# Two attention layers and a mixture of experts on one core: an order of small work at three places of the run

## The chip, the core and the metric

One Trainium2 chip, of which the kernel uses one core. The metric is the device time of one launch in microseconds (us). TensorE, VectorE, ScalarE and GpSimd compute; SyncE (SP) issues nearly all DMAs. In the rows of the profile TensorE is PE (PEld: its weight loads), VectorE is DVE, ScalarE is ACT, GpSimd is POOL, and SPq is SP's queue of DMA issues.

## What is computed

For each of 8 batches of 512 rows with 256 columns, with six vectors per batch made from a small input c:

```python
h = layernorm(x) * (1 + ca) + sa
x = x + ga * attention(h)              # 16 heads of width 16, causal, float32
h = layernorm(x) * (1 + cb) + sb
x = x + gb * ffn(h)
# ffn: layernorm with gain and bias, attention with 32 heads of width 8
# and no mask, o = att @ wo + x, then for every 256 rows one expert:
# y = gelu(o @ w1[e] + b1[e]) @ w2[e] + b2[e]
# mod = silu(c) @ wmod gives sa, ca, ga, sb, cb, gb; the gates ga and gb
# keep their sign and get a magnitude of at least 0.25
```

## The kernel before, in words

Attention a=0 is the causal one with 16 heads, a=1 the wide one with 32. A **step** (b, a, s) handles four heads and one block of 128 queries or keys. It appears twice: as `maxima` (scores by rows, of which VectorE takes the maximum of each row, L1535, L1804, L1807) and, seven or eight steps later, as `scores` and `values` (transposed scores, exponentials on ScalarE into `probs`, L1340, and the product with v, L1579). When the four steps of a group of four heads are through `maxima`, their row maxima are turned (`max_rows`, VectorE and GpSimd), stored to DRAM (`store_max`, L1080) and loaded from there as three extra rows of `q_stack` (`load_max`, L1090); the `scores` of that group wait for this load.

q and k of one batch come from `qk`: TensorE projects one half of one tile (L1496), ScalarE takes the bf16 top (L1290), VectorE subtracts it from the bank (L1790, into `rest`), GpSimd splits the rest (L1160, L1162), SP stores three parts to DRAM (L990). `stacks` loads them back as q_stack and k_stack (L876, for the first unit of batch 0 L887), a unit of eight heads at a time.

Beside the steps runs **side work**: norms (`layernorm`, nine pieces: two of statistics, one that joins them, three of a first guess, GpSimd's Newton steps, two that scale, L1754), transposes of normed rows (`to_features`, L1471, drained with scale and shift by VectorE into `act_T`, L1776), `qk`, `v`, the output products, and the experts: `expert_in` with `gelu` in one **cluster** of eight products in a row (`place_cluster`), `expert_out` in quarters. All this is placed by hand: `place` and `place_units` give an item a slot, four to a step (`place_units` writes step 15, slot 1 as 151), and the list that results, the plan, is walked by each of the five engines in the same order. So an engine's queue order is the plan's order, and an item's waits hold everything behind it on that engine, SP's queue included.

The run has 384 steps: 48 early ones (the causal attention of batches 0 to 2, section "before" of `sections`), then passes of 48 steps (`place_pass`: the wide attention of batch n with the causal one of batch n + 2 and the experts of batch n - 1 beside them), and at the end `place_tail`, 64 steps: the wide attentions of batch 6 (steps 0 to 31) and batch 7 (steps 32 to 63), beside them the experts of batches 5 and 6 and batch 7's norms and projections. Maxima run eight steps ahead, so they end with step 55. The experts of batch 7 follow after step 63.

Ahead of the early steps stands the prologue. Its last part on VectorE (L1910 to L1933): copies of turned weights, then the gates from the products with wmod (`gates`, L1914 to L1929, four rows that SP stores as `mod_rows`), then the section "second": batch 1's scaling, its two transposed tiles, and four of its eight `qk` subtractions. On TensorE (L1699 to L1704) "second" is walked (`v` of batch 0, the two transposes, four `qk`), then six products with zeros (`zero_products(GAP_PRODUCTS)`), then it waits for the gates (`mod_rows_made`) and enters the early steps. Banks `side`, `scores0`, `scores2` take turns in these items (`EARLY_BANKS`). `idle_products` are three products with zeros into the bank `out`.

`blanks` stores zeros to DRAM for slices of q that hold none (two DMAs of 256 KB each, L1104); `ffn_loads` loads the four weights of the wide attention (256 KB each) and the gain and bias of its norm (L1109 to L1112); `ffn_weights` copies two of these in another order on VectorE.

## Time and profile before

| | us |
|---|---|
| median of 3 runs | 1494.91 |
| their range | 1493.57 to 1497.73 |
| the profiled execution | 1497.91 |
| its span, first to last instruction | 1496.2 |
| TensorE busy | 1401.9 (94%) |
| VectorE busy | 1130.8 (76%) |
| ScalarE busy | 1003.1 (67%) |
| GpSimd busy | 488.1 (33%) |

Busy shares are means over stages with different limits. A row of a timeline is: start, duration, engine, line, operation, out<-in, count, and in brackets how long the engine was idle before it and which engine and tile ended that. A row of the table by stretches is: stretch, its length, busy time of PE, PEld, DVE, ACT, POOL with the number of instructions, the granted TensorE clock (1.00 is 2.4 GHz, 0.50 is 1.2 GHz), the busy share of the DMA engines, and GB/s moved.

### The profile page before, as it was taken

The numbers are of one execution on the slowest core, as the hardware profiler recorded it, in microseconds if no ns is written. First come the engines' busy times: TensorE is split into PE (matmuls) and PEld (weight loads), VectorE is DVE, ScalarE is ACT, GpSimd is POOL, SyncE is SP. The second block draws the span as 40 slices with busy tenths as digits, with TensorE's granted clock in tenths as the row PEclk, the third lists the DMA queues.
The fourth block names the chain that finished last, engine by engine and source line by source line (L and its number), as shares of the span: only waits on it lengthen the run. The fifth ranks groups of instructions, "written<-read, shape, count | busy, mean of one in ns | idle before, by whom it ended". The sixth has DMA issues, their size and how long they took to land.

```text
span 1496.2 us, 29811 instructions
## 1 busy us (share of the span) xinstructions
PE 1401.9 (94%) x9581; PEld 595.2 (40%) x9585; DVE 1130.8 (76%) x2858; ACT 1003.1 (67%) x2086; POOL 488.1 (33%) x1242
## 2 busy tenths in 40 slices
PE   8888898998999999999999999999999989998988
PEld 5433343332434344433434334343344324342437
DVE  6687789988686878778687886868876787767621
ACT  4254666887677676767767676776767766777772
POOL 3344554332331533224341433415332133302100
PEclk9999999999999999999999999999999999999999
DMA  7776544555382655547365453835646342524330
GB/s 223 186 177 177 121 131 141 161 147 113 109 216 79 175 119 157 147 122 192 95 177 137 142 138 108 214 100 155 138 111 180 106 100 70 170 82 130 113 105 15
DMA packets 193888, 204.97 MB, mean 137 GB/s; under 512 B 58433, under 2 KB 143745, under 8 KB 193737
## 3 DMA queue, kind: packets, MB, share of 16 engines
q1 hardware_dynamic: 189960, 200.53, 50.1%
q10 hardware_dynamic: 3776, 2.53, 0.6%
q8 instruction: 82, 1.34, 0.4%
q14 instruction: 70, 0.57, 0.1%
HBM read 123.99 MB, written 79.02 MB: 136 GB/s over the span
## 4 chain that ended last, share of the span: by engine, by line
PE 68%; DVE 10%; ACT 7%; DMA 5%; SPq 4%; issue 4%; POOL 1%; DVEq 0%; ACTq 0%; POOLq 0%
PE bank_out L1579 16%; PE bank_scores L1557 12%; PE bank_max L1535 9%; PE bank_side L1676 7%; PE bank_side L1496 6%; DVE max_column L1807 4%; PE bank_max L1656 3%; PE bank_side L1509 3%; ACT probs L1340 3%; DMA max_rows<-max_parts 2%; PE bank_side L1656 2%; DVE bank_max L1804 2%; PE bank_scores L1656 2%; PE bank_side L1629 2%; PE bank_side L1617 2%
## 5 line engine op out<-in xcount | busy, mean ns | idle before, releaser
L1340 ACT ACTIVATE probs<-bank_scores 128x512 f32<-128x512 f32 (+3 forms) x1536 | 753.2, 544 | 285.9 <-PE bank_scores L1557 280.2
L1807 DVE TENSOR_REDUCE max_column<-bank_max 128x1 f32<-128x512 f32 x1024 | 653.8, 683 | 98.2 <-PE bank_max L1535 93.7
L1579 PE MATMUL bank_out<-probs,v_tile 128*9 128x512 f32 (+4 forms) x3072 | 362.4, 544 | 5.2 <-ACT out_raw L1355 1.6
L1557 PE MATMUL bank_scores<-q_stack,k_stack 64*128 64x512 bf16 (+3 forms) x2048 | 314.3, 344 | 38.6 <-ACT probs L1340 28.5
L1535 PE MATMUL bank_max<-k_stack,q_stack 64*128 64x512 bf16 (+3 forms) x2048 | 308.6, 337 | 25.5 <-DVE max_column L1807 10.8
L1804 DVE CUSTOM_DVE_ANT_0 bank_max<-bank_max,causal 128x384 f32<-128x384 f32 (+3 forms) x512 | 242.0, 515 | 108.0 <-PE bank_max L1535 104.9
L1557 PEld LDWEIGHTS bank_scores<-q_stack,k_stack 64*128 64x128 bf16 x2048 | 81.1, 93 | 426.7 <-issue 410.8
L1174 POOL CAST max_parts<-max_row 128x32 bf16<-128x32 f32 x96 | 22.4, 233 | 400.6 <-DVE max_row L1820 399.8
L1535 PEld LDWEIGHTS bank_max<-k_stack,q_stack 64*128 64x128 bf16 x2048 | 101.9, 94 | 96.9 <-issue 61.7
L1676 PE MATMUL bank_side<-w_out,hidden_T 128*128 128x256 f32 x448 | 126.6, 405 | 0.0
L1192 POOL TENSOR_SCALAR_AFFINE_SELECT probs<-probs 128x512 f32<-128x512 f32 x128 | 81.6, 638 | 70.5 <-ACT probs L1340 69.7
L1579 PEld LDWEIGHTS bank_out<-probs,v_tile 128*9 128x9 f32 (+1 forms) x3072 | 47.5, 90 | 129.7 <-issue 93.4
L1676 PEld LDWEIGHTS bank_side<-w_out,hidden_T 128*128 128x128 f32 x448 | 75.9, 189 | 46.6 <-issue 39.7
L1804 DVE DVE_READ_ACCUMULATOR2_ANT max_column<- 128x1 f32 x512 | 72.6, 142 | 0.0
L1496 PE MATMUL bank_side<-act_T,wk 128*128 128x256 f32 x240 | 69.4, 412 | 3.1 <-DVE rest L1790 2.5
L1496 PE MATMUL bank_side<-act_T,wq 128*128 128x256 f32 x240 | 67.4, 403 | 4.4 <-DVE rest L1790 3.9
L1509 PE MATMUL bank_side<-wv,act_T 128*128 128x256 f32 x244 | 69.7, 408 | 0.5
L1355 ACT ACTIVATE out_raw<-bank_out 128x512 f32<-128x512 f32 x96 | 58.1, 605 | 1.3 <-PE bank_out L1579 1.2
L1160 POOL CAST partsk<-rest 128x256 bf16<-128x256 f32 x60 | 23.8, 396 | 94.7 <-DVE rest L1790 94.4
L1656 PE MATMUL bank_max<-expert_xT,w_in 128*128 128x256 f32 x240 | 54.2, 379 | 0.0
L1509 PEld LDWEIGHTS bank_side<-wv,act_T 128*128 128x128 f32 x244 | 41.9, 191 | 28.4 <-issue 13.8
L1290 ACT ACTIVATE partsk<-bank_side 128x256 bf16<-128x256 f32 x60 | 23.0, 384 | 43.5 <-PE bank_side L1496 43.5
(157 smaller groups left out, 1371.3 us busy)
## 6 DMA issues: line engine op xcount, KB each, us to landing
q_stack<-q_parts SPq DMA_DIRECT2D x124, 256.0 KB, 4.5
k_stack<-k_parts SPq DMA_DIRECT2D x124, 192.0 KB, 6.1
out_raw<-out_raw SPq DMA_DIRECT2D x74, 256.0 KB, 2.6
w_in<-in_L_ffn_w_dram SPq DMA_DIRECT2D x15, 1024.0 KB, 5.1
w_out<-in_L_ffn_w_dram SPq DMA_DIRECT2D x15, 1024.0 KB, 7.6
q_parts<-partsq SPq DMA_DIRECT2D x32, 384.0 KB, 2.6
k_parts<-partsk SPq DMA_DIRECT2D x32, 384.0 KB, 3.0
q_parts<-partsq SPq DMA_DIRECT2D x32, 256.0 KB, 3.1
```

Source lines behind the costliest of these rows:

```text
L1192: pool.affine_select(out=tile, in_=tile, compare_op=ALU.is_ge, fill=0.0, base=0, pattern=[[0, GROUP], [1, P]], channel_multiplier=-1).then ...
L1340: nc.scalar.activation(probs[s % 2][:, head_at(k), q0:S], region[bank][:, q0:S], ACT.Exp, scale=float(WIDTH[a]) ** -0.5).then_inc(drained[ ...
L1355: nc.scalar.activation(out_raw[:, g % 2, :], outb[:, :], ACT.Copy).then_inc(drained["out"], 1)
L1496: ins = pe.matmul(region[bank][:, 0:S // 2], w_qkv[a][t][:, cc, oc * P:(oc + 1) * P], act_T[:, cc, cols], start=(cc == 0), stop=(cc == C - 1))
L1509: ins = pe.matmul(region[bank][:, 0:D], act_T[:, cc, t * P:(t + 1) * P], w_qkv[a][2][:, cc, :], start=(cc == 0), stop=(cc == C - 1))
L1535: ins = pe.matmul(region[to][:, 0:keys], q_stack[buf][rows, at, qt * P:(qt + 1) * P], k_stack[buf][rows, at, 0:keys], start=(i == 0), stop ...
L1557: ins = pe.matmul(region[to][:, q0:S], k_stack[buf][rows, at, kt * P:(kt + 1) * P], q_stack[buf][rows, at, q0:S], start=(i == 0), stop=last)
L1579: ins = pe.matmul(outb[32 * k:32 * k + WIDTH[a] + 1, q0:S], v_tile[a][:, kt, g * GROUP + k, :], probs[s % 2][:, k, q0:S], start=(kt == 0), ...
L1656: ins = pe.matmul(region[bank][:, k * EXP_TOK:(k + 1) * EXP_TOK], w_in_of(b, j)[:, cc, ft * P:(ft + 1) * P], expert_xT[:, cc, j * EXP_TOK: ...
L1676: ins = pe.matmul(region[bank][:, 0:D], hidden_T[:, ft, k * P:(k + 1) * P], w_out_of(b, j)[:, ft, :], start=(ft == 0), stop=(ft == FT - 1))
L1804: v.tensor_tensor_reduce(region[bank][:, 0:keys], region[bank][:, 0:keys], causal[:, S - keys:S], 1.0, -3e38, ALU.add, ALU.max, dst).then_ ...
L1807: v.tensor_reduce(dst, region[bank], AX_X, ALU.max).then_inc(drained[bank], 1)
```

## The change

Three places change. In the prologue VectorE walks batch 1's scaling and transposed tiles ahead of the gates and its four subtractions after them; TensorE's six products with zeros behind "second" become three between the transposes and the projections. In the early section, batch 0's weights for the wide attention (`ffn_loads`) move from slot 32 to 56, their copy (`ffn_weights`) from 63 to 83, and the blanks of the wide attention from slots 44 and 46 to 54 and 88; the loads of maxima of the groups concerned stand at slots 37, 53, 69 and 85. In `place_tail` batch 7's norms, transposes and projections, batch 5's and 6's experts and their loads and stores get other slots; the attention steps themselves and the hops of their maxima keep theirs. Nothing is added to or taken from what is computed.

```diff
-FIRST_PRODUCTS, GAP_PRODUCTS, STEP_PRODUCTS = 18, 6, 3
+FIRST_PRODUCTS, STEP_PRODUCTS = 18, 3
...
 def place_tail(plan, first):   # b = 7, n = 6, e = 5
...
-    place_units(plan, first, (33, 41, 43, 51), out_items(b))
+    place_units(plan, first, (33, 41, 43, 53), out_items(b))
...
-    place_units(plan, first, (53, 61), in_pieces("ffn_sum", e, 0))
-    place_units(plan, first, (63, 71), in_pieces("ffn_sum", e, 1))
+    place_units(plan, first, (51, 61, 61, 61, 61, 61, 61, 73, 81), layernorm_items(b, 1))
+    place_units(plan, first, (63, 73), in_pieces("ffn_sum", e, 0))
+    place_units(plan, first, (83, 91), in_pieces("ffn_sum", e, 1))
+    place_units(plan, first, (82, 91), [("ffn_input", b, 0), ("ffn_input", b, 1)])
+    place_cluster(plan, first, 93, e, 0, layernorm_items(b, 2)[:2])
+    place_units(plan, first, (101, 101, 101, 101, 101, 121, 123), layernorm_items(b, 2)[2:])
+    place_expert_out(plan, first, (101, 103, 113, 123), e, 0, 0)
+    place_units(plan, first, (132, 252, 253), [("load_expert_in", e, 1), ("store_y", e, 0), ("load_expert_out", e, 1)])
+    place_units(plan, first, (133, 141), features_items(b, 2))
+    place_units(plan, first, (143, 151, 153, 163, 173, 183, 193, 203), qk_items(1, b))
+    place_units(plan, first, (11, 93, 193, 251, 333, 411),
+                [("stacks", n, 4), ("stacks", n, 5), *(("stacks", b, u) for u in UNITS[1])])
+    place_expert_out(plan, first, (213, 223, 233, 243), e, 0, 1)
...
-    place_units(plan, first, (61, 61), layernorm_items(b, 1)[:2])
-    place_cluster(plan, first, 73, e, 0, norm_under(b, 1))
-    place_units(plan, first, (83, 91), [("ffn_input", b, 0), ("ffn_input", b, 1)])
-    place_expert_out(plan, first, (81, 83, 93, 103), e, 0, 0)
-    place_units(plan, first, (103, 111, 113, 113, 113, 113, 113, 133, 141), layernorm_items(b, 2))
-    place_expert_out(plan, first, (113, 123, 133, 143), e, 0, 1)
-    place_units(plan, first, (93, 152, 153), [("load_expert_in", e, 1), ("store_y", e, 0), ("load_expert_out", e, 1)])
-    place_units(plan, first, (151, 153), features_items(b, 2))
-    place_units(plan, first, (11, 93, 211, 251, 333, 411),
-                [("stacks", n, 4), ("stacks", n, 5), *(("stacks", n + 1, u) for u in UNITS[1])])
-    place_units(plan, first, (161, 163, 173, 183, 193, 203, 213, 223), qk_items(1, n + 1))
-    place_units(plan, first, (231, 251), features_items(n + 1, 1))
-    place_units(plan, first, (233, 241, 243, 253), v_items(1, n + 1))
-    place_cluster(plan, first, 263, n - 1, 1)
-    place_expert_out(plan, first, (271, 273, 283, 293), n - 1, 1, 0)
-    place_expert_out(plan, first, (303, 313, 323, 333), n - 1, 1, 1)
-    place_units(plan, first, (342, 351, 352), [("store_y", n - 1, 1), ("load_gate", n + 1), ("load_expert_out", n, 0)])
+    place_units(plan, first, (253, 263, 273, 283), v_items(1, b))
+    place_units(plan, first, (291, 293), features_items(b, 1))
+    place_cluster(plan, first, 303, e, 1)
+    place_expert_out(plan, first, (311, 313, 323, 333), e, 1, 0)
+    place_expert_out(plan, first, (343, 353, 363, 373), e, 1, 1)
+    place_units(plan, first, (382, 391, 401), [("store_y", e, 1), ("load_gate", b), ("load_expert_out", n, 0)])
...
-    place_cluster(plan, first, 523, n, 1)
+    place_cluster(plan, first, 533, n, 1)
...
-    place_expert_out(plan, first, (531, 533, 543, 553), n, 1, 0)
-    place_expert_out(plan, first, (563, 573, 583, 593), n, 1, 1)
+    place_expert_out(plan, first, (541, 543, 553, 563), n, 1, 0)
+    place_expert_out(plan, first, (573, 583, 593, 603), n, 1, 1)
...
-    place_units(plan, first, (521, 522), [("load_last_in", n + 1), ("load_last_out", n + 1)])
+    place_units(plan, first, (591, 601), [("load_last_in", n + 1), ("load_last_out", n + 1)])
...
 def sections():
...
-    second = [*v_items(0, 0), ("stacks", 0, 0), *norm_1[NEWTON_PIECE + 1:], *features_items(1, 0), *qk_items(0, 1)[:4]]
+    second = [*v_items(0, 0), ("stacks", 0, 0), *norm_1[NEWTON_PIECE + 1:], *features_items(1, 0), ("idle_products", 0, 102), *qk_items(0, 1)[:4]]
...
-    place(beside, 32, [("ffn_loads", 0)])
-    place(beside, 63, [("ffn_weights", 0)])
-    place_at(beside, (44, 46), [("blanks", 1, 0), ("blanks", 1, 1)])
+    place(beside, 56, [("ffn_loads", 0)])
+    place(beside, 83, [("ffn_weights", 0)])
+    place_at(beside, (54, 88), [("blanks", 1, 0), ("blanks", 1, 1)])
...
-            zero_products(GAP_PRODUCTS)
...
+            walk(dve, {"layernorm": layernorm, "to_features": to_features}, ("second",))
             dve.wait_ge(pro_filled, 8)
             gates = ((0, region["max1"][0:BATCHES, 0:D]), (1, region["max1"][0:BATCHES, D:2 * D]))
...
-            walk(dve, {"layernorm": layernorm, "to_features": to_features, "qk": qk}, ("second",))
+            walk(dve, {"qk": qk}, ("second",))
```

## Rows read from the trace of the kernel before

**Rows 1.** Table by stretches: prologue, early section, passes, tail (columns above).

```profile
0.00:43.66 43.66, 36.54 (x159) 24.28 (x161) 26.79 (x74) 17.31 (x28) 16.88 (x53) 0.92 0.76 221
43.66:228.80 185.14, 161.18 (x1411) 69.16 (x1412) 146.54 (x538) 94.56 (x245) 86.53 (x212) 0.99 0.61 153
228.80:1209.70 980.90, 940.95 (x6486) 384.18 (x6486) 784.96 (x1927) 701.77 (x1453) 334.19 (x848) 1.00 0.53 142
1209.70:1456.20 246.50, 228.80 (x1366) 89.42 (x1365) 167.22 (x309) 179.99 (x340) 50.47 (x130) 0.99 0.39 111
```

**Rows 2.** Table by stretches: the first and the last of three at 1.2 GHz.

```profile
35.03:41.86 6.83, 6.17 (x15) 4.94 (x16) 1.67 (x4) 1.15 (x3) 2.13 (x4) 0.50 0.90 204
...
1304.79:1308.20 3.41, 3.41 (x12) 1.21 (x12) 1.41 (x3) 0.00 (x0) 0.91 (x4) 0.50 0.23 73
```

**Rows 3.** Timeline of DVE, 26 to 44 us (columns above).

```profile
27.88 0.41 DVE L1917 TENSOR_SCALAR hidden_T<-bank_max 8x256 f32<-8x256 f32 x1 [1.64 <-PE bank_max L1695]
...
31.89 1.36 DVE L1754 TENSOR_SCALAR normed<-x_in,mean_var,rstd 128x256 f32<-128x256 f32 x4
...
38.19 0.43 DVE L1790 TENSOR_TENSOR rest<-bank_scores,partsq 128x256 f32<-128x256 f32 x1 [2.60 <-ACT partsq L1290]
```

**Rows 4.** Timeline of PE, 26 to 44 us.

```profile
33.39 0.63 PE L1471 MATMUL bank_scores<-ident,normed 128*128 128x128 f32 x4 [1.78 <-DVE normed L1754]
...
35.69 3.75 PE L1496 MATMUL bank_scores<-act_T,wq 128*128 128x256 f32 x8 [1.23 <-DVE act_T L1776]
...
43.66 0.29 PE L1535 MATMUL bank_max<-k_stack,q_stack 64*128 64x128 bf16 x4
```

**Rows 5.** Tile `root`, 20 to 30 us: count, min/median/max ns, first and last start.

```profile
L903 POOL TENSOR_TENSOR rstd<-root,rstd x3: 198/198/200, 26.5 to 28.8; 128x4 f32<-128x4 f32 x3
```

**Rows 6.** Timeline of SP's DMA issues, 40 to 66 us.

```profile
46.93 2.58 SPq L876 DMA_DIRECT2D q_stack<-q_parts  x4
...
61.93 0.58 SPq L1090 DMA_DIRECT2D q_stack<-max_rows  x2
```

**Rows 7.** Table by stretches: the first maxima; a stretch with blanks in the queue.

```profile
43.66:64.20 20.54, 18.21 (x105) 8.39 (x106) 14.57 (x61) 2.99 (x8) 5.94 (x14) 1.00 0.90 229
...
111.20:117.70 6.50, 4.93 (x47) 1.83 (x45) 5.96 (x20) 2.15 (x8) 3.40 (x6) 1.00 0.88 292
```

**Rows 8.** Timeline of PE: scores of batch 1's first and second group begin.

```profile
119.85 0.61 PE L1557 MATMUL bank_scores<-q_stack,k_stack 64*128 64x512 bf16 x4 [3.72 <-DMA q_stack<-max_rows]
...
136.16 0.61 PE L1557 MATMUL bank_scores<-q_stack,k_stack 64*128 64x512 bf16 x4
```

**Rows 9.** Timeline of POOL, 100 to 128 us: the last split of batch 1's first maxima.

```profile
105.55 0.24 POOL L1181 TENSOR_TENSOR max_parts<-max_row,max_parts 128x32 bf16<-128x32 f32 x1
```

**Rows 10.** Timeline of SP's DMA issues, 92 to 140 us.

```profile
94.93 0.48 SPq L1109 DMA_DIRECT2D w_out<-in_L_ffn_wq_dram  x1
...
97.50 0.47 SPq L1112 DMA_DIRECT2D lnb_T<-in_L_ffn_ln_b_dram  x1
...
107.74 3.35 SPq L1104 DMA_DIRECT2D q_parts<-x_res  x2
111.19 2.98 SPq L1080 DMA_DIRECT2D max_rows<-max_parts  x3
117.97 0.59 SPq L1090 DMA_DIRECT2D q_stack<-max_rows  x2
...
127.66 0.57 SPq L1090 DMA_DIRECT2D q_stack<-max_rows  x2
```

**Rows 11.** Table by stretches: tail step 30 with one piece, step 38 without.

```profile
1334.43:1337.54 3.11, 3.11 (x22) 1.02 (x20) 2.73 (x5) 2.17 (x4) 0.00 (x0) 1.00 0.52 133
...
1359.04:1361.82 2.78, 2.22 (x18) 0.48 (x16) 2.54 (x5) 2.17 (x5) 0.00 (x0) 1.00 0.71 225
```

**Rows 12.** Timeline of SP's DMA issues, 1290 to 1304 us: batch 7's first stacks.

```profile
1297.47 1.28 SPq L876 DMA_DIRECT2D q_stack<-q_parts  x2
```

**Rows 13.** Timeline of PE, 1300 to 1306 us: batch 7's first wide maxima.

```profile
1304.39 0.39 PE L1535 MATMUL bank_max<-k_stack,q_stack 64*128 64x512 bf16 x2 [1.77 <-DMA k_stack<-k_parts]
```

More of the change, by code:

```diff
@@ L399, in place_tail @@
-    place_units(plan, first, (293,), [("load_expert_in", n, 0)])
-    place_expert_out(plan, first, (271, 273, 283, 293), n - 1, 1, 0)
-    place_units(plan, first, (323,), [("keep_v", n + 1)])
-    place_expert_out(plan, first, (303, 313, 323, 333), n - 1, 1, 1)
-    place_units(plan, first, (342, 351, 352), [("store_y", n - 1, 1), ("load_gate", n + 1), ("load_expert_out", n, 0)])
+    place_units(plan, first, (51, 61, 61, 61, 61, 61, 61, 73, 81), layernorm_items(b, 1))
+    place_units(plan, first, (63, 73), in_pieces("ffn_sum", e, 0))
@@ L404, in place_tail @@
+    place_cluster(plan, first, 303, e, 1)
+    place_units(plan, first, (333,), [("load_expert_in", n, 0)])
+    place_units(plan, first, (323,), [("keep_v", b)])
+    place_expert_out(plan, first, (311, 313, 323, 333), e, 1, 0)
+    place_expert_out(plan, first, (343, 353, 363, 373), e, 1, 1)
+    place_units(plan, first, (382, 391, 401), [("store_y", e, 1), ("load_gate", b), ("load_expert_out", n, 0)])
     place_units(plan, first, (413, 421), in_pieces("ffn_sum", n, 0))
     place_units(plan, first, (423, 431), in_pieces("ffn_sum", n, 1))
-    place_units(plan, first, (442, 433, 433), [("keep_x", n + 1), ("bias_columns", n), ("bias_part", n + 1, 0)])
+    place_units(plan, first, (442, 433, 433), [("keep_x", b), ("bias_columns", n), ("bias_part", b, 0)])
@@ L407, in place_tail @@
     place_cluster(plan, first, 433, n, 0)
-    place_units(plan, first, (451,), [("load_expert_in", n, 1)])
+    place_units(plan, first, (463,), [("load_expert_in", n, 1)])
     place_expert_out(plan, first, (441, 443, 453, 463), n, 0, 0)
@@ L411, in place_tail @@
     place_units(plan, first, (512, 513), [("store_y", n, 0), ("load_expert_out", n, 1)])
-    place_cluster(plan, first, 523, n, 1)
-    place_units(plan, first, (551,), [("load_expert_in", n + 1, 0)])
-    place_expert_out(plan, first, (531, 533, 543, 553), n, 1, 0)
-    place_expert_out(plan, first, (563, 573, 583, 593), n, 1, 1)
-    place_units(plan, first, (571, 602, 603), [("bias_columns", n + 1), ("store_y", n, 1), ("load_expert_out", n + 1, 0)])
+    place_cluster(plan, first, 533, n, 1)
+    place_units(plan, first, (561,), [("load_expert_in", b, 0)])
+    place_expert_out(plan, first, (541, 543, 553, 563), n, 1, 0)
+    place_expert_out(plan, first, (573, 583, 593, 603), n, 1, 1)
+    place_units(plan, first, (581, 612, 613), [("bias_columns", b), ("store_y", n, 1), ("load_expert_out", b, 0)])
     place_units(plan, first, (511, 533, 533, 561, 583), heads_items(n + 1, 1, 0))
-    place_units(plan, first, (521, 522), [("load_last_in", n + 1), ("load_last_out", n + 1)])
+    place_units(plan, first, (591, 601), [("load_last_in", n + 1), ("load_last_out", n + 1)])
     place_units(plan, first, (613, 623), [("ffn_sum", n + 1, 0, 0), ("ffn_sum", n + 1, 1, 0)])
@@ L1699, in _ @@
             zero_products(1)
-            walk(pe, {"v": v, "to_features": to_features_noted, "qk": qk}, ("second",), in_pieces=True)
-            zero_products(GAP_PRODUCTS)
+            walk(pe, {"v": v, "to_features": to_features_noted, "qk": qk, "idle_products": idle_products}, ("second",), in_pieces=True)
             pe.wait_ge(pro_drained, 9)
```

## The prediction, made before the change was run

> **What bounds the kernel now.** I read the busy times of the engines by stage first, because TensorE carries the kernel and the change touches only three stages of it [rows 1]. The reader is to see that in the middle passes (228.80 to 1209.70 us) TensorE is busy 940.95 of 980.90 us, 96%, and that the idle time sits at the ends: 43.66 - 36.54 = 7.1 us in the prologue, 185.14 - 161.18 = 24.0 us in the early section, 246.50 - 228.80 = 17.7 us in the tail. Second I read the granted clock. Three stretches of these stages run at 1.2 instead of 2.4 GHz, 6.83 us in the prologue, 3.41 us in the early section, 3.41 us in the tail (first and last of the three are shown) [rows 2]. Each came just after one of the idle gaps that are read below, and in each TensorE does half of the work that it does at 2.4 GHz. Third, for each stage, the timeline of the engine that ends its longest gap. All times are of one profiled execution, 1497.91 us with a span of 1496.2 us; that is 3.0 us above the median of the three runs, 1494.91 us. I make the sum against 1497.91 and take the same absolute gain off the median.
>
> **Part 1, the norm of batch 1 ahead of the gates.** Before, VectorE starts the gates at 27.88 us and scales batch 1's norm only at 31.89 us, so the gates cost 31.89 - 27.88 = 4.0 us [rows 3]. TensorE has nothing for 1.78 us, transposes at 33.39 us, is idle again for 1.23 us and projects from 35.69 us, at 1.2 GHz until 41.86; the first maxima start at 43.66 us [rows 2, 4]. After, VectorE does the norm as soon as GpSimd's last Newton step is there, 28.8 + 0.2 = 29.0 us [rows 5]; scaling takes 1.36 us [rows 3], to 30.4 us. TensorE is free at 33.39 - 1.78 = 31.6 us [rows 4], so the norm has left its path. The transposes keep their place relative to the projections (35.69 - 33.39 = 2.3 us), which gives 33.9 us for the first projection, 1.8 us sooner. Now the gates stand between act_T and the first subtraction: 33.9 + 4.0 = 37.9 us. Queued behind them on VectorE are the four subtractions, and the fourth projection waits for the first of these, because it reuses that bank (three banks take turns). 37.9 us, 0.4 for the subtraction [rows 3] and 0.9 for the projection (two took 3.75 us at 1.2 GHz, so 0.94 each at 2.4) [rows 4] make 39.2 us for the first maxima: 4.5 us sooner if the clock holds.
>
> How much of that stays is set by the SP queue. GpSimd's splits follow the subtractions, and those run one after another behind the gates, so the store of k, the next stack loads (the first four at 46.93 us) and, in the queue behind them, the landing of the first store of maxima move about as the first projection does, by 1.8 us and not by 4.5 [rows 6]. In this stretch the DMA engines are busy 0.90 of the time [rows 7], so the queue and not TensorE paces the first load of maxima at 61.93 us, and the scores wait for that load. TensorE then waits some 2 us before its first scores, which may again cost clock. Ends: 0 (the gap and a new 3.41 us at 1.2 GHz eat the 1.8) and 4.5 us (the queue has slack). I take **2.0**, near the low row. The three idle products between transposes and projections lie in that 2.3 us gap and cost nothing; the six that go away stood on the path, but the queue covers them.
>
> **Part 2, blanks and weights behind the loads of maxima.** I call the store of a group's maxima to DRAM and their load back into q_stack a hop. TensorE waits 3.72 us at 119.85 us for the hop of batch 1's first group [rows 8], its longest gap after the start. GpSimd had the maxima ready at 105.55 + 0.24 = 105.8 us [rows 9], but SP issued their store at 111.19 us [rows 10]: 5.4 us late. What stands in front on SP is visible there: six weight loads from 94.93 to 97.97 us (3.0 us) and two pairs of blank stores, the second of which holds SP for 3.35 us at 107.74. The change moves all of these behind this load of maxima. SP then has the store out at 106 to 107 us, some 4 to 5 us sooner, with about 2 MB out of its way, so that the load should land near 114 us. The scores are due at 119.85 - 3.72 = 116.1 us; the 2 us between are what is left if something else is late next, and that would be the store's landing. Gain: 3.72 and half of the 3.41 us at 1.2 GHz that followed, 5.4 us.
>
> Against it: one blank pair (0.5 MB) and the weights (1 MB) now stand in front of the next hop, whose load was issued at 127.66 us while its scores came at 136.16 us [rows 8, 10], 8.5 us of cover, 6.6 after a landing of 119.85 - 117.97 = 1.9 us. The cover shrinks by 1.7 us (the clock that is won) to about 4.8, and grows by what the queue in front of it is shorter (the store of k no longer waits for the late load, at most 5 us). 1.5 MB take 5.1 us at 292 GB/s or 6.6 us at 229 GB/s [rows 7]. So the new wait lies between 0 and 1.8 us, or 5.4 us if the queue in front is no shorter and the clock drops once more. I take 0.4: **5.0** for part 2, ends 0 and 5.4. The Trainium skill ("DMA: Bandwidth & Descriptors", Queues, rings and completion order) says that each DMA engine consumes the descriptors of one queue in ring order, which speaks against this part: bytes that are moved back stand in front of somebody else. By that page's table of measured bandwidth, 6.15 us for 1 MB, my estimate for 1.5 MB would be 9.2 us, the gain of this part about 2.6 us less, and the sum 1485 instead of 1482. The second blank pair goes behind the hop after that and meets an idle stretch; the copies of the weights on VectorE move by five steps, at the same cost, and what needs them comes twelve steps later.
>
> **Part 3, the last two attentions.** A step is one block of keys for four heads. A step with one piece of side work (a projection tile, a quarter of an expert's output) takes 3.11 us with TensorE full; one without takes 2.78 us with TensorE busy 2.22, since the exponentials on ScalarE then set the pace [rows 11]. So a piece that leaves a step with two and enters an empty one saves 0.56 us. Counting pieces in the two plans, among the 56 steps that still have maxima: before, steps 0, 1, 34 to 40 and 51 are empty, ten; after, 0, 1, 38 to 40, 51 and 52, seven. 3 x 0.56 = 1.7 us. One more piece moves from these to step 60, where no maxima run and TensorE has room: 3.11 - 2.22 = 0.9. Together 2.5 us. Second, batch 7's projections run two steps sooner, and its first stacks are planned for step 19 instead of 21. Before, they were issued at 1297.47 us [rows 12] and TensorE waited 1.77 us for them at 1304.39 us [rows 13]; two steps are 6.2 us, so the wait goes, and with it half of the 3.41 us at 1.2 GHz behind it: 3.5 us. What is late next there is the bank that VectorE empties, as in every step. Third, batch 7's two transposes no longer fall into the step in which ScalarE also copies ffn_xT; that is a gain of at most one or two gaps of the size of 0.56, and I put 0.5. Against it: seven pieces of batch 7's first norm ran beside an expert's matrix products, where VectorE was idle; now they run in ordinary steps, in which VectorE is busy 2.73 of 3.11 us [rows 11]. Their scaling alone is 1.36 us, the statistics as much again at most, and four steps have 4 x 0.38 = 1.5 us to spare: the cost is 0 to 2.7 us, and I take 0.8, about the overhang of 2.7 over 1.5. Loads of the last expert's weights move from step 52 to 59 and 60; they stand in front of the load of the other expert's w_out, which is then issued near step 61; the rest of the attention, the last sums and that expert's whole first layer lie before its use. I cost that at nothing, and at 4.4 us (1 MB at 229 GB/s) if this cover is gone. SP also waits for batch 5's output at step 25 instead of 15; queued behind it are the load of w_out, first used at step 31, and the store of maxima of step 28. Sum 2.5 + 3.5 + 0.5 - 0.8 = **5.7**; ends 2.5 + 3.5 - 2.7 = 3.3 and 2.5 + 3.5 + 1.1 = 7.1.
>
> **Sum.** 2.0 + 5.0 + 5.7 = 12.7 us: 1497.9 - 12.7 = 1485.2 in the profiled execution, **1482** against the median. With all low ends 3.3, with all high ends 17.0: 1478 to 1492.
>
> **Rivals.** (a) The hop only moves: the weights make the next load of maxima late by what the first was. For it speak the 0.90 of DMA share earlier and the ring order; against it the 8.5 us of cover. It gives 1482 + 5 = 1487. (b) The tail gives back what the empty steps win: VectorE falls behind by the whole 2.7 us of the norm, and the stacks come as late as before: 2.5 - 2.7 = -0.2, so 1482 + 5.9 = 1488. For it speaks VectorE's small slack, against it the two steps of lead. (c) Both, 1493, which is no change. (d) **Slower**: with the six products gone and TensorE waiting for the gates, the clock falls in the prologue and stays at 1.2 GHz through the stage of the first maxima and beyond. TensorE has 18.21 us of work in the 20.54 us from 43.66 [rows 7]; at 1.2 GHz that is 36.4 us, 15.9 more than the stage took; a second such stretch at the section's share of work (161.18 of 185.14 us, 0.87) adds 2 x 0.87 x 20.54 - 20.54 = 15.2, and 1482 + 31 = 1513. The point from which it decides is 2 x 12.7 = 25 us at the low clock: less than that only eats into the gain. Against it speak the rows: in that stage TensorE idles in short gaps and the granted clock is 1.00, and in the step without side work it idles a fifth of the time at 1.00 as well [rows 7, 11]. The Trainium skill ("TensorE: Matmul & The Clock Gate", A second HAM failure mode) describes just this, short idle gaps between groups of matrix products that make the clock go back and forth; the rows named do not show it.
>
> **How the numbers follow.** Forecast 0.60 (own range 1478 to 1487), (a) 0.16, (b) 0.12, (c) 0.07, (d) 0.05. The range takes in (a) and (b) and a little of (c), and on the low side 1.5 us for the scatter of the median: 1476 to 1491. About 0.3%, 4.5 us, is what a measurement of this kernel tells from no change. Faster by more: 0.60 + most of (a) and (b), 0.25 = 0.85; slower: (d), 0.04 without the part of it that ends within 0.3%; the rest, 0.11, is the same.
>
> **What would show it.** Right: first projection of batch 1 near 34 us at clock 1.00, the first scores about 2 us sooner; no gap over 1.5 us before the scores of batch 1's first group, no stretch at 1.2 GHz there; no wait for k_stack at the start of batch 7's wide maxima; fewer gaps of 0.56 us before scores in steps 34 to 37. Wrong: a gap at the scores of batch 1's second group (a), gaps behind max_column in the tail's steps 5 to 9 (b), a stretch at 0.50 longer than 7 us after 35 us (d).

## The result and the profile after

After: 1489.54 us in the median of 19 runs (1484.71 to 1494.84); before, on the same chip, 1496.31 us (19 runs). The ratio is 0.996, 95% interval 0.995 to 0.997, that is 6.8 us faster. The forecast was 12.7 us: the sign and the range held, the size was about twice what came.

The profiled execution of after took 1488.8 us, its span is 1487.1 us. The table by stretches of after, with the boundaries of [rows 1] (first maxima, end of the early section, start of the tail, end of step 63), and behind it the stretches at 1.2 GHz, to hold against [rows 2]:

```profile
0.00:39.01 39.01, 32.85 (x154) 21.81 (x157) 26.07 (x73) 16.93 (x27) 14.37 (x48) 1.00 0.75 224
39.01:230.40 191.39, 165.46 (x1411) 69.50 (x1412) 146.29 (x539) 94.94 (x246) 88.52 (x217) 0.96 0.61 153
230.40:1208.50 978.10, 940.90 (x6486) 384.02 (x6486) 784.51 (x1927) 701.78 (x1453) 334.15 (x848) 1.00 0.53 142
1208.50:1447.90 239.40, 226.05 (x1366) 88.67 (x1364) 166.49 (x309) 179.70 (x340) 50.87 (x130) 1.00 0.40 114
...
62.18:65.59 3.41, 3.40 (x18) 0.48 (x12) 2.04 (x7) 2.17 (x4) 0.40 (x1) 0.50 0.29 103
69.01:72.42 3.41, 3.41 (x21) 0.67 (x20) 1.22 (x5) 0.73 (x2) 0.52 (x1) 0.50 0.31 81
147.51:154.34 6.83, 6.21 (x36) 2.69 (x36) 1.90 (x11) 2.88 (x6) 1.83 (x6) 0.50 0.28 85
```

The prologue is 4.65 us shorter (39.01 for 43.66), but the early section, where part 2 was meant to win 5.0 us, is 6.25 us longer (191.39 for 185.14). Its granted clock fell from 0.99 to 0.96: 13.65 us of it ran at 1.2 GHz, where before it was 3.41. The passes took 2.8 us less without an edit of their own; why is not shown, and part of it is scatter, since the kernel with the prologue alone, whose passes and tail are those of before, took 1.7 us less than before between the same instructions. The tail is 7.1 us shorter, and nothing of it runs at 1.2 GHz any more.

Where the early section lost it, the timeline of PE in after shows: the first group of batch 1 no longer waits (3.72 us in [rows 8]); the third waits instead.

```profile
115.59 0.61 PE L1557 MATMUL bank_scores<-q_stack,k_stack 64*128 64x512 bf16 x4
...
148.12 1.03 PE L1557 MATMUL bank_scores<-q_stack,k_stack 64*128 64x512 bf16 x4 [4.16 <-DMA q_stack<-max_rows]
```

The timeline of SP's DMA issues in after, 100 to 148 us (columns as in [rows 10]); behind it the same of before, 120 to 146 us; and then, in after, GpSimd's last split of each group's maxima and of batch 2's k, which tell when the stores could have gone:

```profile
105.35 3.64 SPq L1080 DMA_DIRECT2D max_rows<-max_parts  x3
112.35 0.59 SPq L1090 DMA_DIRECT2D q_stack<-max_rows  x2
112.99 1.57 SPq L990 DMA_DIRECT2D k_parts<-partsk  x3
114.59 1.23 SPq L1104 DMA_DIRECT2D q_parts<-x_res  x2
115.87 0.60 SPq L1109 DMA_DIRECT2D w_out<-in_L_ffn_wq_dram  x1
...
119.98 0.47 SPq L1112 DMA_DIRECT2D lnb_T<-in_L_ffn_ln_b_dram  x1
...
123.06 2.42 SPq L1080 DMA_DIRECT2D max_rows<-max_parts  x3
127.89 0.57 SPq L1090 DMA_DIRECT2D q_stack<-max_rows  x2
128.51 1.57 SPq L990 DMA_DIRECT2D k_parts<-partsk  x3
133.91 2.57 SPq L876 DMA_DIRECT2D q_stack<-q_parts  x4
...
138.63 1.70 SPq L1080 DMA_DIRECT2D max_rows<-max_parts  x3
...
146.09 0.82 SPq L1090 DMA_DIRECT2D q_stack<-max_rows  x2
```

```profile
123.11 2.32 SPq L1080 DMA_DIRECT2D max_rows<-max_parts  x3
...
128.89 1.58 SPq L990 DMA_DIRECT2D k_parts<-partsk  x3
...
145.47 0.56 SPq L1090 DMA_DIRECT2D q_stack<-max_rows  x2
```

```profile
118.16 0.24 POOL L1181 TENSOR_TENSOR max_parts<-max_row,max_parts 128x32 bf16<-128x32 f32 x1
...
122.62 0.67 POOL L1162 TENSOR_TENSOR partsk<-rest,partsk 128x256 bf16<-128x256 f32 x1
...
132.96 0.25 POOL L1181 TENSOR_TENSOR max_parts<-max_row,max_parts 128x32 bf16<-128x32 f32 x1
```

The reader is to follow one delay down the queue. The first group's store goes out at 105.35 us, 5.8 us sooner than in [rows 10]: that is the win. Then SP issues a pair of blanks, at 114.59, and weights for 119.98 + 0.47 - 115.87 = 4.6 us. The second group's maxima are ready at 118.4 us and stored at 123.06, 4.7 late; its load, at 127.89, is no sooner than the 127.66 of [rows 10]. The store of batch 2's k stands behind that load: ready at 123.3, issued at 128.51, 5.2 late. Batch 2's stacks wait for the landing of that store, to 133.91; and the third group's maxima, ready at 133.2, wait behind the stacks to 138.63, and their load goes out at 146.09. So from 123 us on SP does everything when it did it before, to within 1.3 us, while TensorE is 5 us sooner. The second hop had cover for that; the third had not. How much of it ends as a wait differs between executions: the kernel with batch 7's first stacks two steps later, whose early section is that of after, waits 1.71 us at this place (its line stands there).

### The profile page after: what moved, and what is told of

The parts are those of the page before. It is cut to its first block, busy times and chain, and to the rows that moved or that the text cites. A ratio compares the mean times of both kernels' runs of the same rounds, so it can differ in the third digit from the quotient of the medians.

```text
span 1487.1 us, 29804 instructions
## 1 busy us (share of the span) xinstructions
PE 1398.3 (94%) x9578; PEld 590.9 (40%) x9582; DVE 1128.7 (76%) x2858; ACT 1002.8 (67%) x2086; POOL 487.9 (33%) x1242
## 4 chain that ended last, share of the span: by engine, by line
PE 74%; DVE 10%; ACT 7%; issue 3%; DMA 3%; SPq 2%; POOL 1%; DVEq 0%; ACTq 0%; POOLq 0%
PE bank_out L1579 18%; PE bank_scores L1557 13%; PE bank_max L1535 10%; PE bank_side L1496 7%; PE bank_side L1676 7%; PE bank_side L1509 4%; PE bank_max L1656 4%; DVE max_column L1806 3%; ACT probs L1340 3%; DVE bank_max L1803 2%; PE bank_side L1656 2%; PE bank_side L1617 2%; PE bank_scores L1656 2%; PE bank_side L1629 2%; DMA max_rows<-max_parts 2%
## 5 line engine op out<-in xcount | busy, mean ns | idle before, releaser
L1496 PEld LDWEIGHTS bank_side<-act_T,wq 128*128 128x128 f32 x240 | 40.8, 189 | 26.8 <-DVE rest L1789 11.1
```

The source lines that it names most:

```text
L1496: ins = pe.matmul(region[bank][:, 0:S // 2], w_qkv[a][t][:, cc, oc * P:(oc + 1) * P], act_T[:, cc, cols], start=(cc == 0), stop=(cc == C - 1))
```

## The experiments

Ratios are to the kernel before on the same chip, with the 95% interval in brackets. The first three do one part of the change alone; the others are edits of after.

**The prologue alone** (the parts of the diff in `second` and in VectorE's and TensorE's walks, with the tail and the early section of before).

> The kernel before with the change of the prologue alone. Theory A (parts add up; the norm ahead of the gates brings the first scores 2.6 us sooner, and two stretches of 3.41 us at 1.2 GHz behind TensorE's 2 us wait before them give 2.1 back): first scores near 61.6 us in the trace, granted clock 0.50 for some 7 us behind them, and all in all 0.5 us faster (0 to 1.5). Theory B (SP's queue keeps its absolute time from there on, so that a TensorE that is earlier only waits longer for the maxima of batch 1's first group): that gap grows from 3.72 us by what was won, and the end moves by 0.0. Theory C (the clock stays up and the 2.6 us are kept): 2.6 faster.

Measured: 0.9995 (0.9986 to 1.0004). In its trace the first scores come at 62.30 us, 1.9 us sooner than before (64.22). Behind them 6.83 us run at 1.2 GHz, from 67.99 us; the table by stretches shows a part of that, and step 7 begins 0.5 us later than before. At batch 1's first group SP issues the load at 118.01 us, where [rows 10] have it at 117.97, and TensorE waits 3.34 us:

```profile
119.96 1.03 PE L1557 MATMUL bank_scores<-q_stack,k_stack 64*128 64x512 bf16 x4 [3.34 <-DMA q_stack<-max_rows]
```

```profile
69.00:73.00 4.00, 3.78 (x23) 0.78 (x21) 1.65 (x7) 0.95 (x3) 0.47 (x1) 0.50 0.41 120
```

The part is worth nothing clear of noise by itself; C's 2.6 us is outside the interval. A and B both lie in it, and the trace has a piece of each: as A has it, the low clock behind the first scores took the gain back; as B has it, SP kept its time. But the wait at batch 1's first group did not grow, as B wanted; it is 0.4 us shorter than before.

**The early section alone** (the three lines on ffn_loads, ffn_weights and blanks).

> The kernel before with the change of the early section alone (weights and blanks behind the loads of maxima). Theory A (the wait has moved within SP's queue to batch 1's third group): the 3.72 us gap at the scores of the first group is gone (5 us won), a new gap of 4 us stands before the scores of the third group with a stretch at 1.2 GHz behind it, and the sum is between 0.9 us faster and 2.1 us slower. Theory B (the new gap comes from the other parts, not from this one): no such gap, 5 us faster.

Measured: 1.0009 (0.9999 to 1.0018), that is 1.3 us slower by the ratio. The trace has no gap at the first group and, in the timeline of PE, this one at the third, with 6.83 us at 1.2 GHz around it:

```profile
146.54 1.03 PE L1557 MATMUL bank_scores<-q_stack,k_stack 64*128 64x512 bf16 x4 [3.86 <-DMA q_stack<-max_rows]
```

Theory A: this part alone makes the new wait, and pays back all that it won.

**The tail alone** (`place_tail` of after).

> The kernel before with the change of the tail alone. Theory A (the tail's gain is its own): 7.1 us faster than before, nothing else moves, no wait for k_stack at batch 7's first wide maxima and no stretch at 1.2 GHz there. Theory B (the tail gains only together with the earlier parts): less than 4 us.

Measured: 0.995 (0.9937 to 0.9963), 7.5 us. The tail in its trace takes 239.0 us, as in after, and its first wide maxima of batch 7 follow without a wait. Theory A. The three ratios multiplied give 0.9954, the whole change gave 0.996: the parts add up, and the tail is all of the gain that is clear of noise.

**Batch 2's stacks behind the third hop.** Which place in SP's chain holds the third group?

```diff
-    place(beside, 72, [("stacks", 2, 0)])
+    place(beside, 86, [("stacks", 2, 0)])
```

> The kernel after, with the stack loads of batch 2's first unit (eight DMAs, 1.75 MB) placed behind the load of the maxima of batch 1's third group instead of in front of their store. Theory A (these loads, which wait for the landing of the store of k, hold that group's store and load on SP): the gap of 4.16 us before the scores of the third group goes to under 1 us, the stretch at 1.2 GHz behind it goes too, 4 to 7 us faster than the kernel after, that is 11 to 14 us faster than before. Theory B (the weights' bytes in front hold everything on SP and in the rings): the gap stays at 3 us or more. Theory C (the wait goes to the next place): the first maxima of batch 2 wait for their stacks by 3 to 5 us, and the end moves by less than 2 us against the kernel after.

Measured: 0.9956 (0.9942 to 0.997), the same as after. The scores of the third group now start on time, but the next instruction on PE's timeline waits as long as they did, for the other transfer; SP issued the third group's load at 136.90 us and the stacks at 137.59:

```profile
144.51 0.60 PE L1557 MATMUL bank_scores<-q_stack,k_stack 64*128 64x512 bf16 x4
148.94 0.39 PE L1535 MATMUL bank_max<-k_stack,q_stack 64*128 64x128 bf16 x4 [3.82 <-DMA k_stack<-k_parts]
```

Theory C. With this order the stacks are held by the hop instead of the hop by the stacks, and one wait is exchanged for another. Whether something further ahead makes both late is not shown by this run; the next one asks that.

**The weights behind the third hop.**

```diff
-    place(beside, 56, [("ffn_loads", 0)])
-    place(beside, 83, [("ffn_weights", 0)])
+    place(beside, 90, [("ffn_loads", 0)])
+    place(beside, 111, [("ffn_weights", 0)])
```

> The kernel after, with the six loads of ffn_loads at slot 90, behind the load of the maxima of batch 1's third group, instead of at slot 56 (their copy on VectorE at slot 111 instead of 83). Moving batch 2's stacks alone had only exchanged the wait for the maxima for a wait for k_stack, so the store of k in front of both is late. Theory A (the 4.6 us that SP spends on the weights at 115.9 to 120.5 us are what makes the stores of q, of maxima and of k of this stretch 4.4 to 5.2 us later than GpSimd had them ready): they go out about 4.5 us sooner, the gap of 4.16 us before the scores of the third group and the stretch at 1.2 GHz behind it go, and the time falls by 4 to 7 us against the kernel after. Theory B (the store of k is late because its projection is late, not because of SP): SP only waits longer, the gap stays at 3 us or more, no gain. Theory C (the wait goes one group further, to the fourth, as the weights now stand in front of that hop): a gap of 3 us or more there, and a gain under 2 us.

Measured: 0.9931 (0.9909 to 0.9952), 10.4 us faster than before. SP's timeline, to be held against that of after above, and PE's:

```profile
118.15 2.35 SPq L1080 DMA_DIRECT2D max_rows<-max_parts  x3
123.30 0.57 SPq L1090 DMA_DIRECT2D q_stack<-max_rows  x2
123.92 1.57 SPq L990 DMA_DIRECT2D k_parts<-partsk  x3
127.65 2.58 SPq L876 DMA_DIRECT2D q_stack<-q_parts  x4
...
132.64 1.71 SPq L1080 DMA_DIRECT2D max_rows<-max_parts  x3
140.83 0.80 SPq L1090 DMA_DIRECT2D q_stack<-max_rows  x2
```

```profile
142.84 0.61 PE L1557 MATMUL bank_scores<-q_stack,k_stack 64*128 64x512 bf16 x4 [0.22 <-DMA q_stack<-max_rows]
```

Every store and load of the chain went out 4.6 to 6.3 us sooner, and the gap of 4.16 us is 0.22. From the start of step 20 to that of step 26 this trace wins 6.9 us on that of after; in the medians the gain on after is about 4 us by the ratios. The edit moves the copies on VectorE too, and some 0.8 us of the 6.9 lie in steps 21 and 22, where after has its copies (134.17 us) and gaps behind max_column. Theory A; the fourth group, where theory C put the wait, has none.

**The weights in SP's idle time.** In the kernel above the weights' bytes and SP's time to issue them moved together. Slot 70 lies where SP waits for the landing of k anyway, but ahead of the stacks and of the third group's store.

```diff
-    place(beside, 56, [("ffn_loads", 0)])
-    place(beside, 83, [("ffn_weights", 0)])
+    place(beside, 70, [("ffn_loads", 0)])
+    place(beside, 103, [("ffn_weights", 0)])
```

> The kernel after with the weights at slot 70, behind the store of k of batch 2 and ahead of its stack loads, where SP waits some 3.8 us for the landing of that store anyway. It tells SP's time from the bytes. Theory A (only SP's time for issuing counts): as good as slot 90, no gap before the third group, 4 to 7 us faster than the kernel after. Theory B (the 1 MB stands in the rings ahead of the 1.75 MB of stacks and of the store of maxima behind them, and counts with 3.5 to 4.5 us): a gap of 1 to 4 us stays before the third group, and the gain is 0 to 4 us.

Measured: 0.9931 (0.9912 to 0.995), the same as at slot 90. The wait at the third group on PE's timeline, and the third group's store and load on SP's:

```profile
144.30 0.61 PE L1557 MATMUL bank_scores<-q_stack,k_stack 64*128 64x512 bf16 x4 [0.66 <-DMA q_stack<-max_rows]
```

```profile
134.95 1.71 SPq L1080 DMA_DIRECT2D max_rows<-max_parts  x3
142.54 0.56 SPq L1090 DMA_DIRECT2D q_stack<-max_rows  x2
```

From this store to its load pass 7.6 us, with 1 MB of weights issued ahead of the stacks. In the five traces that have the weights behind the hop it is 6.4 to 8.2 us (140.83 - 132.64 = 8.2 in the one above), so no delay by the megabyte shows here. Nor was SP's time quite free: the six DMAs took 3.3 us where SP waits 2.1 us in the kernel above, the stacks went out 1.6 us later and the third store 1.3 us behind its maxima. There was cover for that, and a wait of 0.66 us is left. So SP's time for issuing was the main price, as theory A has it. The prediction had weighed the other reading: by the Trainium skill ("DMA: Bandwidth & Descriptors", Queues, rings and completion order) the descriptors in one ring are consumed in order on each DMA engine, and the prediction took from it that bytes moved back delay what stands behind them. At this hop no run shows such a delay. At the second hop, where after has the weights directly in front, a small one can't be ruled out: from store to load pass 4.8 to 6.2 us in the five traces with the weights there and 4.3 to 5.2 in the nine without.

**Six products with zeros before the first scores.**

```diff
+    place(beside, 27, [("idle_products", 0, 27), ("idle_products", 0, 28)], 0)
```

> The kernel after, with six products with zeros (1.6 us) in front of the first scores, where TensorE waits 2.11 us for the first load of maxima. Theory A (the idle 2 us are what the two stretches at 1.2 GHz behind them come from): granted clock 1.00 from 62 to 73 us, the first values begin 2 us sooner, 1.5 to 2.5 us faster than the kernel after by step 20 of the run if nothing takes it back; if SP's queue keeps its time, the gap before batch 1's third group grows by the same 2 us and the end moves by 0. Theory B (the stretches come from the many short gaps behind max_column in that stage): the clock falls as before and nothing moves.

Measured: 0.9945 (0.9926 to 0.9964). The table by stretches, 61 to 73 us, first of this kernel, then of after:

```profile
61.00:73.00 12.00, 8.37 (x76) 2.41 (x74) 7.51 (x32) 5.32 (x12) 2.67 (x7) 1.00 0.24 71
```

```profile
61.00:73.00 12.00, 9.40 (x62) 2.37 (x64) 6.65 (x28) 5.03 (x12) 2.13 (x6) 0.72 0.28 84
```

At 1.00 TensorE is busy 8.37 us for 76 instructions, at 0.72 it is 9.40 us for 62. All six profiles with the new prologue and without these products have 3.41 to 6.83 us at 1.2 GHz behind the first scores, after a wait of 1.72 to 2.90 us; of the four with them, whose wait is 0.20 to 1.22 us, one has 3.41 us, and that is the one with the shortest wait. That the products keep the clock up is likely from this, not proven: the median is 2.2 us below that of after by the ratios, but the intervals overlap. The gap at the third group is still there, 3.04 us, since the weights stood at slot 56.

**Both**, weights at slot 90 and the six products.

> The kernel after with both edits, the weights at slot 90 and the six products with zeros. Theory A (both causes are separate, SP's queue in front of the third group and the clock behind the first scores): 6 to 9 us faster than the kernel after, 13 to 16 us faster than before, which is the size of the forecast. Theory B (what the filled clock wins is taken back at one of the hops, since SP paces them): no more than the weights alone give.

Measured: 0.9919 (0.9899 to 0.9938), 12.3 us faster than before: 1482.29 us, beside 1494.58 of the kernel before on that chip. This is a little under A's 13 us. The interval overlaps with that of the weights alone, so B, by which the products add nothing, is not ruled out.

**The copies of the weights five slots later.** In the trace of the kernel with both, VectorE copies the weights in the slot of a norm; this run has both and the copies moved.

```diff
-    place(beside, 111, [("ffn_weights", 0)])
+    place(beside, 116, [("ffn_weights", 0)])
```

> The kernel after with the weights at slot 90 and the six products with zeros, and the copies of the weights on VectorE at slot 116 instead of 111, where they stood in front of the seven pieces of a norm (the trace of that kernel has VectorE busy 4.62 of 5.00 us at 150 to 155, a gap of 1.40 us on TensorE behind max_column at 156.95 and a stretch of 3.41 us at 1.2 GHz behind it). Theory A (the copies' 1.05 us in the same slot as the norm made that gap): gap under 0.7 us, 1 to 3 us faster than with slot 111, 14 to 16 us faster than before. Theory B (the norm alone makes it): no change, 12 to 13 us faster than before.

Measured: 0.9918 (0.9902 to 0.9933). The gap behind max_column is 0.52 us in place of 1.40, and its trace wins 1.9 us on the other's between steps 28 and 31; this execution lost 1.3 us in another place, to a low clock at 67 us. In the median nothing shows. A holds for the gap, B for the time.

**The prologue of before with the later fixes** (tail of after, weights at slot 90, prologue of before).

> The kernel after with the weights at slot 90 (copies at 111) and with the prologue of before: gates ahead of the norm on VectorE, six products with zeros behind the projections, no products in front of the first scores. It measures what the prologue is worth when no late hop of batch 1 takes it back; beside it stand the same kernel with the new prologue (0.9931 of before, 10.4 us) and with the new prologue and the products in front of the first scores (0.9919, 12.3 us). Theory A (the first scores come 2 us sooner, and the clock behind them is lost unless the wait is filled): 2 to 3 us slower than with the new prologue and the fill, about as fast as with the new prologue alone (within 1 us). Theory B (the queue of SP had taken the prologue's gain, and with its hops out of the way it comes out without the fill too): 2 us slower than the new prologue alone. Theory C (it is worth nothing in either): the same as both, 10 to 12 us faster than before.

Measured: 0.9924 (0.9909 to 0.9939), as fast as the new prologue with the weights there (0.9931) and not measurably slower than with the six products too (0.9919): theory C, within intervals of 2 us to either side. This execution is the key to the prologue, because its clock did not fall at 35 us. PE's, VectorE's and SP's timelines:

```profile
35.56 1.97 PE L1496 MATMUL bank_scores<-act_T,wq 128*128 128x256 f32 x8 [1.23 <-DVE act_T L1776]
...
40.48 0.29 PE L1535 MATMUL bank_max<-k_stack,q_stack 64*128 64x128 bf16 x4
```

```profile
37.12 0.42 DVE L1790 TENSOR_TENSOR rest<-bank_scores,partsq 128x256 f32<-128x256 f32 x1 [1.66 <-ACT partsq L1290]
```

```profile
39.88 1.63 SPq L990 DMA_DIRECT2D q_parts<-partsq  x3
...
59.40 0.58 SPq L1090 DMA_DIRECT2D q_stack<-max_rows  x2
```

And the same lines of after:

```profile
33.68 1.97 PE L1496 MATMUL bank_scores<-act_T,wq 128*128 128x256 f32 x8 [0.59 <-issue]
...
39.01 0.28 PE L1535 MATMUL bank_max<-k_stack,q_stack 64*128 64x128 bf16 x4
```

```profile
33.49 0.40 DVE L1917 TENSOR_SCALAR hidden_T<-bank_max 8x256 f32<-8x256 f32 x1
...
37.49 0.73 DVE L1789 TENSOR_TENSOR rest<-bank_scores,partsq 128x256 f32<-128x256 f32 x2
```

```profile
40.22 1.62 SPq L990 DMA_DIRECT2D q_parts<-partsq  x3
...
59.36 0.58 SPq L1090 DMA_DIRECT2D q_stack<-max_rows  x2
```

In after TensorE projects 1.9 us sooner, and the first subtraction still begins at 37.49 us, because the gates now stand in front of it; with the old order at full clock it begins at 37.12. So the store of q goes out no sooner (40.22 against 39.88), and the first load of maxima is at 59.4 in both. In these two traces the orders are worth the same where the clock holds. The 61.93 of [rows 6] came from the 6.83 us at 1.2 GHz of [rows 2], and those are not a fixed cost of the old order: the same code ran with 6.83 us of it in two profiles (before; the tail alone), with 3.41 in one (the early section alone) and with none in this.

**Without the three products between transposes and projections** (the kernel with both, less these three).

> The kernel after with the weights at slot 90 and the six products in front of the first scores, but without the three products with zeros between the transposes and the projections of batch 1. Theory A (they keep the clock up over the wait for act_T): a stretch at 1.2 GHz of 3.4 to 6.8 us behind 35 us comes back, the first projections take up to twice as long, the first scores come 0 to 2 us later. Theory B (with the norm early that wait is too short to matter): granted clock 1.00 as before, no difference over 0.5 us.

Measured: 0.9916 (0.9902 to 0.993); clock 1.00 to 90 us. Theory B: they cost nothing that shows, and the clock of this execution held without them. This is the lowest ratio found, 1481.50 us (beside 1493.85 before on that chip), though it can't be told from the others with the weights behind the third hop.

**Batch 7's first stacks two steps later.**

```diff
-    place_units(plan, first, (11, 93, 193, 251, 333, 411),
+    place_units(plan, first, (11, 93, 211, 251, 333, 411),
```

> The kernel after with batch 7's first stacks at step 21 of the tail, where the kernel before has them, instead of at step 19; its projections stay two steps sooner. Theory A (the wait of 1.77 us for k_stack came from the late store of k, so the projections' place decides): no wait at batch 7's first wide maxima, the clock stays, no change against the kernel after. Theory B (the slot of the loads decides): TensorE waits 1 to 2 us there, 3.41 us at 1.2 GHz follow, and the tail gives 3 to 5 us back, so that all in all it is 2 to 4 us faster than before.

Measured: 0.9981 (0.9968 to 0.9994), 3 us slower than after by the ratios. PE's timeline at batch 7's first wide maxima, the wait of [rows 13] back and larger:

```profile
1298.33 0.39 PE L1535 MATMUL bank_max<-k_stack,q_stack 64*128 64x512 bf16 x2 [2.54 <-DMA k_stack<-k_parts]
```

3.41 us at 1.2 GHz follow, and the tail of this trace is 4.3 us longer than that of after. Theory B: the slot of the loads decides.

The early section of this kernel is that of after, and its PE timeline has this at batch 1's third group, with no stretch at 1.2 GHz behind it:

```profile
146.24 0.60 PE L1557 MATMUL bank_scores<-q_stack,k_stack 64*128 64x512 bf16 x4 [1.71 <-DMA q_stack<-max_rows]
```

SP waited 2.1 us for the landing of k's store here, as in before, and 3.8 us in after; why it was longer there is not shown. From step 20 to step 26 this trace gives back 2.5 us. After gives back 7.2, the early section alone 6.9, the kernel with the six products 5.2, all with the same order in SP's queue. So the late chain is in every one of them, and the size of its price is not fixed.

## Why the prediction came out as it did

**The first step that failed is the new wait of part 2**, "between 0 and 1.8 us", taken at 0.4. It was priced as bytes in front of the next hop alone, and there no wait came: the scores were due 2.7 us behind the issue of their load, 130.58 against 127.89 us. But that cover had been 8.5 us, and the prediction let it shrink by 1.7 us only and grow again because "the store of k no longer waits for the late load, at most 5 us". That store did go out 5.6 us sooner, at 112.99 instead of 118.60 us. The queue was no shorter for it: behind it the blanks and the weights took 5.9 us of SP's time (114.59 to 120.45), for which the sum has no term, so that the next store of maxima went out at 123.06, as before (123.11), and the second store of k at 128.51 (before 128.89). And the hop behind that has no term either: the lateness ran on through a chain in SP's queue (load of maxima, store of k, its landing, stacks, next store of maxima) to the third group, 4.16 us and the clock behind it. The win at the first group came as forecast: step 15 of after begins 0.5 us sooner than that of before, step 20 5.6 us sooner, a gain of 5.1. What it cost later was 7.2 us instead of 0.4 in this execution: step 26 begins 1.6 us later. Other traces of the same order lost 2.5 to 6.9; in the medians the part alone is 1.3 us slower, with an interval from 0.1 faster to 2.7 slower. Rival (a), that the hop only moves, had the right mechanism, with a chance of 0.16, but named the next group, and gave the price of one wait without the clock. With the weights behind the third hop part 2 gives about 4 us (the prologue of before with the later fixes, 0.9924, against the tail alone, 0.995, measured on two chips, with intervals that overlap a little), near the 5.0 forecast.

**The second is part 1**, 2.0 us forecast, nothing measured. The step that failed is that the store of k, the stacks and the first landing "move about as the first projection does, by 1.8 us", counted as a gain of the order. Against the trace of before the first load of maxima did move, by 2.6 us (59.36 for 61.93), but so it does with the old order at full clock (59.40): what moved it was the clock. The stores follow the first subtraction, and the change puts 4.0 us of gates in front of that. The prediction used just this wait for the fourth projection, and did not apply it to the stores. Likewise the 4.5 us of the first maxima (forecast 39.2 us, measured 39.01) were in good part the clock of one execution: 40.48 us with the old order at full clock. The first scores came 2.6 us sooner in after, and the low clock behind them took 2.1 of that back by step 15. The prediction had named that as its low end, 0, and the low end is what came.

**Part 3** held: 5.7 us forecast, 7.5 by the tail alone, 7.1 between the two traces, at the high end of its range. It is also why the time fell into the stated range at all: the other two parts, 7.0 us in the sum, together gave nothing. The term for the stacks and the clock was 3.5 us; undoing it costs 4.3 in the trace. The rest is 7.1 - 4.3 = 2.8 where the prediction had 2.2; its single terms were not tested. The steps 34 to 37 are full at 3.11 us, as the count of pieces has it. The norm shows, in PE's timeline of after, as two gaps at steps 7 and 8, 1.4 us together; before has one of 0.55 us in this stretch, so 0.8 us are new, as forecast. Rival (b)'s 2.7 did not come, nor its other half, stacks as late as before.

```profile
1232.44 0.39 PE L1535 MATMUL bank_max<-k_stack,q_stack 64*128 64x512 bf16 x2 [0.97 <-DVE max_column L1806]
1237.66 0.39 PE L1535 MATMUL bank_max<-k_stack,q_stack 64*128 64x512 bf16 x2 [0.42 <-DVE max_column L1806]
```

```profile
1235.69 0.39 PE L1535 MATMUL bank_max<-k_stack,q_stack 64*128 64x512 bf16 x2 [0.55 <-DVE max_column L1807]
```

The old tail itself varies: in the trace of the early section alone it takes 244.5 us and not 246.5, with a wait of 1.44 us at batch 7's first wide maxima and no low clock.

**Rival (d)** fell in its size: 13.65 us at 1.2 GHz in the early section, below its point of 25, which ate into the gain and did not turn it.

## What to carry to other kernels

A transfer that leaves the front of one wait in a single issuing queue keeps its issue time somewhere: walk the queue on from the new place, instruction by instruction, until a stretch in which it idles for another reason, and put it there; the next wait alone is not far enough. When an early engine gets earlier, check whether the chain that feeds it gets earlier too. And a gain that contains a stretch of low clock from one profile is to be counted with a low end of nothing, until a second profile of the same code shows it again.

## What the runs showed of the hardware

The same instructions in the same order were granted 1.2 GHz for 6.83, 3.41 or 0 us behind the same idle times (1.78 and 1.23 us) in the prologue. In after, a wait of 2.11 us was followed by two such stretches and one of 4.16 us by 6.83 us. In the kernel with the six products TensorE is busy 8.37 of the 12.00 us from 61 to 73 and keeps 1.00, so short gaps of this kind do not lower it each time.

The six DMAs that load the weights, four of 256 KB and two of 1 KB, took SP 0.47 to 0.48 us each in before, 3.0 us together, whatever their size. In after the same six took 4.6 us, one of 1 KB alone 1.52, and in the other traces that have them at that place 3.5. In front of a late chain that time of SP was the main price; in a stretch in which SP waited anyway, most of it was hidden.
